# Causal attention: the mirrored score matmuls placed ahead of the turning of the maxima

**Profiler page.** How to read it: one execution, slowest core, us unless ns; L and a number is a source line. 1 busy time by engine, 2 the same in 40 slices (tenths; PEclk the granted TensorE clock), 3 DMA queues, 4 the chain that set the end, 5 groups by cost and what they waited for, 6 DMA issues and landing times. The chain is left out here.

```text
span 2212.3 us, 37830 instructions
## 1 busy us (share of the span) xinstructions
PE 1578.1 (71%) x9274; PEld 1034.9 (47%) x9275; DVE 1384.3 (63%) x4509; ACT 800.7 (36%) x1710; POOL 678.7 (31%) x903
## 2 busy tenths in 40 slices
PE   5979999579999907756565656565654358999990
PEld 4855555446676603433333333333332145766660
DVE  2534444444444451699999999999999533444445
ACT  1114443111111103557575757475755321111110
POOL 1321111013332221343535353545443402223321
PEclk9989999689999956878878778787765578999995
DMA  7400000310000024000000000000020051111103
GB/s 262 143 5 11 10 9 5 115 41 33 32 32 33 28 89 149 5 1 6 1 6 0 6 0 6 0 6 1 6 115 1 1 195 43 33 33 33 33 26 116
DMA packets 57858, 92.52 MB, mean 42 GB/s; under 512 B 5968, under 2 KB 47760, under 8 KB 57232
## 3 DMA queue, kind: packets, MB, share of 16 engines
q1 hardware_dynamic: 36592, 57.50, 7.4%
q0 software_dynamic: 7488, 20.46, 2.9%
q10 hardware_dynamic: 13664, 13.38, 2.0%
HBM read 74.81 MB, written 16.52 MB: 41 GB/s over the span
## 5 line engine op out<-in xcount | busy, mean ns | idle before, releaser
L1423 PE MATMUL c_t<-ident,c_prob 128*128 128x128 f32 x512 | 113.2, 360 | 328.8 <-POOL c_prob L1234 328.8
L1902 DVE MATCH_REPLACE8 w_up<-c_top,w_up 128x256 f32<-128x256 f32 x768 | 308.4, 409 | 0.2 <-issue 0.2
L1234 POOL TENSOR_TENSOR c_prob<-w_up,c_prob 128x512 f32<-128x512 f32 x128 | 162.4, 1269 | 430.4 <-ACT c_prob L1773 430.4
L2373 ACT ACTIVATE e_hid<-e_raw 128x512 f32<-128x512 f32 x156 | 98.2, 630 | 530.0 <-DVE e_raw L2403 530.0
L1898 DVE MAX8 c_top<-w_up 128x8 f32<-128x256 f32 x768 | 286.8, 414 | 2.6 <-DVE c_top L1898 1.9
L2323 PE MATMUL e_u<-w_up,e_xgT 128*128 x624 | 285.6, 601 | 1.9 <-DVE e_xgT L2383 1.4
L2344 PE MATMUL e_yb<-w_down,e_hidT 128*128 x1248 | 282.5, 379 | 1.1 <-DVE e_hidT L2391 1.1
L1423 PEld LDWEIGHTS c_t<-ident,c_prob 128*128 128x128 f32 x512 | 72.7, 178 | 372.2 <-POOL c_prob L1234 315.2
L2344 PEld LDWEIGHTS e_yb<-w_down,e_hidT 128*128 128x128 f32 x1248 | 231.2, 190 | 30.7 <-issue 2.5
L2403 DVE TENSOR_TENSOR e_raw<-e_u,r_bias_up 128x512 f32<-128x512 f32 x156 | 107.9, 691 | 147.4 <-PE e_u L2323 147.4
L1773 ACT ACTIVATE c_prob<-w_up,c_neg_max 128x256 f32<-128x256 f32 x256 | 115.9, 500 | 218.7 <-DVE w_up L1902 218.6
(11 more groups left out here) (312 smaller groups left out, 2808.4 us busy)
## 6 DMA issues: line engine op xcount, KB each, us to landing
w_up<-in_L_up SPq DMA_DIRECT2D x16, 1024.0 KB, 14.2
w_down<-in_L_down SPq DMA_DIRECT2D x16, 1024.0 KB, 12.3
r_bias_up<-in_L_b_up SPq DMA_DIRECT2D x2, 4096.0 KB, 18.4
k_rows<-ys ACTq DMA_DIRECT2D x32, 256.0 KB, 2.8
c_cT<-in_ctxT SPq DMA_DIRECT2D x16, 256.0 KB, 2.7
x_rows<-x_all SPq DMA_DIRECT2D x2, 2048.0 KB, 8.5
x_all<-in_x ACTq DMA_DIRECT2D x1, 2048.0 KB, 13.4
e_bias_down<-in_L_b_down SPq DMA_DIRECT2D x2, 1024.0 KB, 4.6
```

The lines of the kernel that those rows point to most:

```text
L1234: nc.gpsimd.tensor_tensor(prob[:, u % 2, :, :], kept[:, u % 2, :, :], prob[:, u % 2, :, :], ALU.subtract).then_inc(c_p_ready, 1)
L1423: last = nc.tensor.transpose(t_bank[:, c:c + P], prob[:, u % 2, h, kt * P:(kt + 1) * P], g.ident[:, :])
L1902: last = nc.vector.match_replace(rest[:, u % 2, h, :], top8[:, u % 2, h, r, :], src[h], NEG)
L2373: nc.scalar.activation(hid[:, c * 512:(c + 1) * 512], raw[:, c * 512:(c + 1) * 512], func)\
```

**Starting point.**

- median of 3 runs: 2208.41 us (2206.13 to 2208.58)
- the profiled execution: its own time, its span: 2214.14 us, 2212.3 us
- busy over the whole span: PE, PEld, DVE, ACT, POOL: 71%, 47%, 63%, 36%, 31%
- from 300 to 350 us, inside this attention: PE, DVE, ACT, POOL busy: 47.09, 22.43, 23.71, 6.14 us of 50
- granted TensorE clock from 300 to 350 us: 1.00
- one batch: from one `tail` (line 812, 299.98 us) to the next (328.31 us): 28.33 us

**Reference program.**

```python
def _L0_xattn_ref(q, k, v, Wq, Wk, Wv, Wo):          # q = x, k = v = ctx
    qh, kh, vh = split(q @ Wq.T), split(k @ Wk.T), split(v @ Wv.T)
    scores = jnp.einsum('bhqd,bhkd->bhqk', qh, kh) / np.sqrt(D_K)
    scores = jnp.where(causal, scores, -jnp.inf)
    attn = jax.nn.softmax(scores, axis=-1)
    out = jnp.einsum('bhqk,bhkd->bhqd', attn, vh)
    return merge_heads(out) @ Wo.T
x = _layernorm(x + _L0_attn_ref(x, ...))
x = _layernorm(x + _L0_xattn_ref(x, ctx, ctx, ...))   # the change acts here
```

**Patch.**

`turn_maxima` and the wait for `ctx_ready` move into `mirror`: for `kt == 0` they now stand behind the four pairs of mirrored score matmuls and ahead of the causal-mask matmuls, where before they stood ahead of the score matmuls. No matmul is added or left out.

```diff
-                def mirror(i, m, kt, at):
+                def mirror(i, m, kt, at, ctx_taken=None):
                     seen = first_query(kt)
                     used = []
                     for j in range(PAIRS):
                         rows = slice(32 * j, 32 * j + 32)
                         used.append(fold(bank_free(at[0], at[1], f"t{kt}", j)[:, :], 2))
                         nc.tensor.matmul(used[j][:, :, seen:S], both[rows, m, 1, kt * P:(kt + 1) * P],
                                          alone[rows, m, :, 0, seen:S], start=True, stop=False)
+                    if kt == 0:
+                        if ctx_taken is not None:
+                            pe.wait_ge(ctx_ready, ctx_taken)
+                        turn_maxima(i, m)
                     if causal:
                         for j in range(PAIRS):
                             nc.tensor.matmul(used[j][:, :, kt * P:(kt + 1) * P], g.ident16[:, :],
                                              g.causalT16[:, :, :], start=False, stop=False)
...
                         to_tokens(i - STEP, 0)
-                        pe.wait_ge(ctx_ready, i - STEP + HALF)
-                        turn_maxima(i - STEP, 1)
-                        mirror(i - STEP, 1, 0, (i, 0))
+                        mirror(i - STEP, 1, 0, (i, 0), i - STEP + HALF)
...
                     if age > 0:
                         to_tokens(i - STEP, 1)
-                        pe.wait_ge(ctx_ready, i)
-                    turn_maxima(i, 0)
-                    mirror(i, 0, 0, (i, 1))
+                    mirror(i, 0, 0, (i, 1), i if age > 0 else None)
...
                 to_tokens(last_base, 0)
-                pe.wait_ge(ctx_ready, last_base + HALF)
-                turn_maxima(last_base, 1)
-                mirror(last_base, 1, 0, (B * STEP, 0))
+                mirror(last_base, 1, 0, (B * STEP, 0), last_base + HALF)
```

**Outcome.** Change in run time: +0.35%.

The changed kernel takes 2216.53 us (median of 20 runs, 2210.64 to 2222.54) against 2208.47 us of the kernel before (20 runs, 2203.43 to 2212.09): ratio 1.0035, 95% interval 1.0027 to 1.0043, that is some 8 us slower.

The account below looks back on a forecast made before the run. TensorE was taken to set the pace. 14 halves losing 0.6 us each (8.4 us), the first losing about 0.5 and the last gaining about 0.6 gave net about +8.4 us: 2217 us, range 2212 to 2221.

Parts of the forecast that it names:

- The change runs into a bank that isn't free: Mirrored scores: pairs one to three start near 311.9, the fourth near 313.15, its bank held until VectorE's maximum behind `normalize`.
- the way to the other side: Fourth pair's bank free at once: last matmul 0.6 us earlier in 15 halves, 2199 us; faster was given 0.06.
- Three early pairs save nothing: Mirrored scores: the four pairs run beside each other, 1.14 us together, so the fourth still ends at about 314.3.
- The step: Turning behind the fourth pair: last matmul starts near 315.4 instead of 314.79, 0.6 us lost in each half.
- The sum: Whole attention: 14 halves with a context lose 8.4 us, first loses about 0.5, last gains about 0.6; net about +8.4 us.
- The very first half: First half of the attention: claimed to lose about 0.5 us.
- The very last half: Last half of the attention, with no scores ahead of it: claimed to gain about 0.6 us.
- its three terms: Causal attention: 14 halves with a context lose 8.4 us, the first loses about 0.5, the last gains about 0.6.

**Why the prediction was right.**

**The change runs into a bank that isn't free.** It was argued that the fourth mirrored pair can't start early, since its PSUM bank was last used by the second pair of the scores just multiplied, and VectorE takes that pair's maximum only behind the normalizing of the context, the very work that TensorE waits for. The trace of the changed kernel shows it: three pairs start 0.53 us behind the start of the turned context, the fourth 1.87 us behind it, released by the maximum, and in the kernel before all four started at 1.87. This late pair, with the turning now behind it, is the main cause of the loss: with the maximum of the second pair taken ahead of the normalizing, and nothing else altered in the changed kernel, the time went from 1.0035 of the kernel before to 0.9958 (0.9944 to 0.9973). VectorE's new order without the change made no difference (1.0001, interval 0.9992 to 1.0010). The prediction had named the freed bank as the way to the other side, with 2199 us for it; measured were 2197.76.

**Three early pairs save nothing.** The pairs contract over 32 rows each and stand in four groups of rows of the array. In the traces eight instructions (four pairs) take 1.14 us, six 1.13, two alone 1.12. The group ends 1.1 us behind its last start, however early the others were. The profile models where a matmul ends, but the starts say the same: the next matmul starts 1.05 us behind the late pair and 1.07 us behind four that start together. The Trainium skill, "TensorEngine Tiling (Array Packing)", section "Tiling Modes", says that different tiles can execute their loads and matmuls in parallel; the trace agrees, with 1.12 us for one pair beside 1.14 for four. With the turning put between the third and the fourth pair, so that three quarters of the matmuls ran inside the old wait and the fourth pair stayed as late, a batch took 28.35 us against 28.33 of the kernel before (ratio 1.0008, interval 0.9996 to 1.0021).

**The turning comes behind the late pair, and its copy is no longer covered.** The step put the last matmul, which adds the maxima, near 0.6 us later in each half: 0.48 us from the turning to ScalarE's copy, 0.60 for the copy, some 0.06 to the matmul, all behind the end of the scores. Measured: 0.58 us in the second half of a pass of the loop and 0.66 in the first, 1.24 us a batch (29.57 against 28.33); as was argued, nothing behind it has slack, and the rest of a pass kept its length. The wait for the copy is 5.3 us in 16 halves. That wait alone doesn't decide: it was 5.3 us as well with the bank free, and that kernel was the fastest.

**The sum.** The stretch from the turned context to the last matmul, taken over all 14 halves with a context, grew by 8.3 us (by 0.39 us in the first of them, by 0.57 to 0.66 in the others), where 8.4 had been put down. The very first half, which has no context to wait for, was said to lose about 0.5 us, without a reason. The size was right, and the runs show where it comes from. From the start of its score matmuls to the last matmul it took 3.98 us against 4.13, a gain, since the kernel before waited 0.93 us there for the split maxima (this stretch varies: it was 4.33 with VectorE's order alone changed, so the gain is 0.15 to 0.35). But from the last matmul to the next mask matmuls it took 3.02 us against 2.23, a loss of 0.79: ScalarE's table load of 1.28 us, which follows the copy, began 0.83 us ahead of the last matmul in the kernel before and 0.03 us ahead of it after the change, and those mask matmuls start 1.76 or 1.77 us behind the first exponentials in both. With the turning between the third and the fourth pair, where the copy is covered, it was 2.24 us. That is a loss of 0.4 to 0.6 us. The very last half, which has no scores ahead of it, was said to gain 0.6. It took 2.79 us in the changed kernel, against 3.53 in the old order at the same clock (the kernel with VectorE's order alone changed): a gain of 0.74. With these the sum is 8.0 to 8.2 us; 2217 us was forecast and 2216.53 measured, against 2208.47. That the forecast came within half a microsecond is partly luck, since the interval of the ratio spans 6.0 to 9.5 us; its three terms, though, are each within some 0.15 us of the traces.

**Less waiting, more time.** TensorE waits 7.0 us less for the turning and the mirrored scores (8.7 us against 15.7), and is busy 15.4 us more on the same 128 mirrored matmuls (34.4 against 19.0), because a group of eight that took 1.14 us now takes 1.13 for six and then 1.12 for two. Busy time is no measure of loss by itself: with the turning between the third and the fourth pair the same matmuls were busy 36.3 us, and the waits for the context and the maxima were gone, for a time that was the same within its interval.

**What to carry to other kernels.**

Before work is moved up to fill a wait, look for what else holds each piece of it, above all who reads its PSUM bank last, and whether that reader stands behind the same work that the wait is for. Here matmuls that run beside each other in groups of rows were done only 1.1 us behind the last start, however early the others were, so the move paid only when all of them could start. Here one reduction moved ahead in another engine's program, into time in which that engine was idle, turned a loss of 8 us into a gain of about 10 (2197.76 against 2208.07 us).

**What the runs showed of the hardware.**

Not expected: the granted clock fell at different places of this attention in different executions of nearly the same work. Windows of 10 us (length, then PE, PEld, DVE, ACT and POOL busy, granted clock, DMA), the kernel before and then the changed one:

```profile
360.00:370.00 10.00, 9.07 (x100) 6.20 (x104) 5.28 (x14) 3.67 (x9) 2.15 (x7) 1.00 0.00 0
370.00:380.00 10.00, 9.16 (x80) 4.63 (x80) 3.32 (x8) 3.77 (x9) 0.00 (x0) 0.73 0.01 2
380.00:390.00 10.00, 8.22 (x58) 4.32 (x50) 1.53 (x4) 3.16 (x6) 1.22 (x5) 0.76 0.00 0
```

```profile
320.00:330.00 10.00, 10.00 (x115) 6.47 (x111) 4.87 (x9) 5.63 (x12) 0.93 (x4) 1.00 0.00 0
330.00:340.00 10.00, 9.31 (x49) 5.22 (x50) 3.37 (x10) 3.60 (x9) 0.90 (x3) 0.83 0.00 0
370.00:380.00 10.00, 9.80 (x102) 5.53 (x100) 5.92 (x13) 2.59 (x5) 1.45 (x6) 1.00 0.00 0
```

In the middle of the first fall, from 376 to 380 us, the granted clock was 0.50, the lower of its two levels (1.2 GHz; 1.00 is 2.4 GHz). In the 10 us window ahead of each fall TensorE had been busy 9.07 and 10.00 us at the full clock. In the kernel before, a group of mirrored scores that began in the lower stretch (at 384.58) took 1.85 us instead of 1.14; in the changed kernel the eight matmuls of one `tail` (at 333.95) took 3.68 instead of 1.99. Such falls are a part of why the spans of the two profiled executions lie only 4.8 us apart (2212.3 and 2217.1) and the medians 8.1 (the kernel before also entered this attention at a lower clock, 0.68 against 1.00 from 160 to 170 us): a difference of this size is read from the batch period at the full clock and from many runs, not from two spans.
